# An attention block in which the output's split and transposition move from TensorE to GpSimd and DMA

### Which function is being tuned?

```python
x_n = _group_norm(x, gn_w, gn_b)
q = _conv1x1(x_n, wq, bq)
k = _conv1x1(x_n, wk, bk)
v = _conv1x1(x_n, wv, bv)
...
attn = jnp.einsum('bhqd,bhkd->bhqk', q, k) * scale
attn = jax.nn.softmax(attn, axis=-1)
out = jnp.einsum('bhqk,bhkd->bhqd', attn, v)
out = out.transpose(0, 1, 3, 2).reshape(bsz, c, h, wd)
out = _conv1x1(out, wp, bp)
return x + out
```

### Which lines change?

The jobs `o` (four fp32 transposes on TensorE, an eviction with v's bias to `oT_hi` on ScalarE, the remainder to `oT_lo` on VectorE) are gone, except for the last block of the last image, which keeps them without the bias. In their place GpSimd splits `o32` into `o_hi` and `o_lo`, and SyncE issues two transposing DMAs for each block. v's bias is taken through the projection once at the start and added to the projection's bias (`bias_y`). Two jobs are placed in other slots: "var" from 8 to 7, the first "y" of the second half from 7 to 8; the last image's first "y" goes behind the last slot.

```diff
-            5: ("o", 1, 1, -1), 7: ("y", 0, 1, -1), 8: ("var", 0, 0, 1), 9: ("y", 1, 1, -1), 10: ("v", 1, 0, 0),
-            12: ("v", 1, 1, 0), 14: ("o", 0, 0, 0), 17: ("k", 0, 0, 1), 18: ("k", 0, 1, 1), 19: ("q", 0, 0, 1),
-            20: ("q", 0, 1, 1), 21: ("o", 0, 1, 0), 23: ("v", 0, 0, 1), 25: ("v", 0, 1, 1), 27: ("k", 1, 0, 1),
-            28: ("q", 1, 0, 1), 29: ("o", 1, 0, 0)}
-
-    LAST_IMAGE = {31: ("y", 0, 0, 0)}
+            7: ("var", 0, 0, 1), 8: ("y", 0, 1, -1), 9: ("y", 1, 1, -1), 10: ("v", 1, 0, 0),
+            12: ("v", 1, 1, 0), 17: ("k", 0, 0, 1), 18: ("k", 0, 1, 1), 19: ("q", 0, 0, 1),
+            20: ("q", 0, 1, 1), 23: ("v", 0, 0, 1), 25: ("v", 0, 1, 1), 27: ("k", 1, 0, 1),
+            28: ("q", 1, 0, 1)}
+
+    OUTPUTS = {13: (0, 0, 0), 21: (0, 1, 0), 29: (1, 0, 0), 5: (1, 1, -1)}
...
+            def transposed(i, j, b):
+                wait(sp, s_y, 4 * (b - 1) + 2 * j + 2)
+                for dst, src, signal in ((oT_hi, o_hi, s_o_hi), (oT_lo, o_lo, s_o_lo)):
+                    wait(sp, signal, nth(i, j, b) + 1)
+                    sp.dma_start(dst[:, i, halves(j)].rearrange("p (t q) -> p t q", q=P), src[:, j, :],
+                                 transpose=True).then_inc(s_oT[j], 16)
...
                 if U is not None:
                     shift_to_row(U)
+                done = output_at(G - 1)
+                if done:
+                    transposed(*done)
                 if g == 2:
                     dup_all("k", 1, b)
...
-                if kind == "o":
-                    wait(pe, s_o32, UNITS * b + 4 * i + 2 * j + 2)
                 if kind == "y":
-                    wait(pe, s_lo["o"], nth(1, j, b) + 1)
+                    wait(pe, s_oT[j], 16 * 4 * (b + 1))
...
-                if kind == "o":
-                    for q in range(QT):
-                        last = nc.tensor.transpose(bank[:, q * P:(q + 1) * P], o32[:, j, q, :], ident[:, :])
...
+            pe.wait_ge(s_bv, 2)
+            for o in range(CT):
+                for t in range(CT):
+                    for n, (w, column) in enumerate(((w_hi, bv_hi), (w_hi, bv_lo), (w_lo, bv_hi))):
+                        last = nc.tensor.matmul(pv[:, o:o + 1], w["p"][:, t, o * P:(o + 1) * P], column[:, t:t + 1],
+                                                start=o == t == n == 0, stop=t == CT - 1 and n == 2,
+                                                skip_group_check=True)
+            last.then_inc(s_wpbv, 1)
             job("v", 0, 0, 0)
...
+            pe.wait_ge(s_bias_y, 1)
...
-            for G in range(TOTAL - LAG, TOTAL - 1):
+            weigh(TOTAL - LAG)
+            job("y", 0, 0, B - 1)
+            for G in range(TOTAL - LAG + 1, TOTAL - 1):
                 weigh(G)
             job("y", 1, 0, B - 1, mxb[0])
...
-                if kind == "o":
-                    nc.scalar.activation(oT_hi[:, i, halves(j)], bank[:, :], ACT.Identity, bias=bv_o[:, i:i + 1])\
-                      .then_inc(s_hi["o"], 1)
...
+            def split_output(i, j, b):
+
+                n = nth(i, j, b)
+                wait(pool, s_o32, 2 * (n + 1))
+                wait(pool, s_oT[j], 32 * (2 * b + i))
+                full = o32[:, j, :, :].rearrange("p q c -> p (q c)")
+                nc.gpsimd.tensor_copy(o_hi[:, j, :], full).then_inc(s_o_hi, 1)
+                wait(pool, s_o_hi, n + 1)
+                nc.gpsimd.tensor_tensor(o_lo[:, j, :], full, o_hi[:, j, :], ALU.subtract).then_inc(s_o_lo, 1)
...
                 if todo and todo[0] == "y":
                     residual(*todo[1:])
+                if output_at(G):
+                    split_output(*output_at(G))
```

More of the change, by code:

```diff
@@ L88, in attention_block @@
         bv_o = sb("bv_o", [P, CT])
+        bv_hi = sb("bv_hi", [P, CT], F16)
+        bv_lo = sb("bv_lo", [P, CT], F16)
+        bias_y = sb("bias_y", [P, CT])
         xin = sb("xin", [P, CT, HW])
@@ L127, in attention_block @@
         o32 = sb("o32", [P, 2, QT, P])
+        o_hi = sb("o_hi", [P, 2, QT * P], F16)
+        o_lo = sb("o_lo", [P, 2, QT * P], F16)
         oT_hi = sb("oT_hi", [P, CT, HW], F16)
@@ L178, in attention_block @@
         s_first_hi = {n: sem(f"s_first_hi_{n}") for n in "kq"}
-        s_hi = {n: sem(f"s_hi_{n}") for n in "kqvo"}
-        s_lo = {n: sem(f"s_lo_{n}") for n in "kqvo"}
+        s_hi = {n: sem(f"s_hi_{n}") for n in "kqv"}
+        s_lo = {n: sem(f"s_lo_{n}") for n in "kqv"}
+        s_o_hi = sem("s_o_hi")
+        s_o_lo = sem("s_o_lo")
+        s_oT = [sem(f"s_oT{j}") for j in range(2)]
+        s_bv = sem("s_bv")
+        s_wpbv = sem("s_wpbv")
+        s_bias_y = sem("s_bias_y")
         s_dup = {n: sem(f"s_dup_{n}") for n in "kq"}
@@ L219, in job_at @@
             b, g = place(G)
-            table = {**JOBS, **(FIRST_IMAGE if b == 0 else LAST_IMAGE if b == B - 1 else {})}
+            table = {**JOBS, **(FIRST_IMAGE if b == 0 else {})}
             if not 0 <= G < TOTAL or g not in table:
@@ L246, in long_at, with output_at @@
             return todo is not None and todo[0] in LONG
+        def output_at(G):
+            b, g = place(G)
+            if g not in OUTPUTS or not 0 <= b + OUTPUTS[g][2] < B or b >= B:
+                return None
+            i, j, rel = OUTPUTS[g]
+            return i, j, b + rel
         def unit(U):
@@ L436, in bank_empty @@
                     wait(pe, s_e32[kind], nth(i, j, b) + 1)
-                elif kind in "vo":
+                elif kind == "v":
                     wait(pe, s_lo[kind], nth(i, j, b) + 1)
@@ L641, in tail_y @@
                 if n == 0:
-                    pe.wait_ge(s_lo["o"], nth(0, 1, B - 1) + 1)
+                    pe.wait_ge(s_oT[1], 16 * (4 * B - 2))
                 half = quarters(n)
@@ L688, in job @@
                                          scale=QKV_SCALE / (Z_SCALE * W_SCALE)).then_inc(s_hi["v"], 1)
-                if kind == "o":
-                    nc.scalar.activation(oT_hi[:, i, halves(j)], bank[:, :], ACT.Identity, bias=bv_o[:, i:i + 1])\
-                      .then_inc(s_hi["o"], 1)
                 if kind == "y":
                     wait(act, s_out, 64 * b)
+                    wait(act, s_bias_y, 1)
                     nc.scalar.activation(y32[:, i, halves(j)], bank[:, :], ACT.Identity,
-                                         bias=vec["p"][:, i:i + 1], scale=1.0 / (O_SCALE * W_SCALE)).then_inc(s_y, 1)
+                                         bias=bias_y[:, i:i + 1], scale=1.0 / (O_SCALE * W_SCALE)).then_inc(s_y, 1)
                 if kind == "mean":
@@ L739, in tail_high @@
                 act.wait_ge(s_tail_o, n + 1)
-                nc.scalar.activation(oT_hi[:, 1, quarters(n)], bank[:, 0:2 * P], ACT.Identity, bias=bv_o[:, 1:2])\
-                  .then_inc(s_tail_hi, 1)
+                nc.scalar.activation(oT_hi[:, 1, quarters(n)], bank[:, 0:2 * P], ACT.Copy).then_inc(s_tail_hi, 1)
             def split_weights(m):
@@ L791, in low @@
                 wait(dve, s_hi[kind], nth(i, j, b) + 1)
[L792 to L800, removed]
+                nc.vector.scalar_tensor_tensor(out=v_rows(v_lo, i, j), in0=gen[:, :].rearrange("p (n d) -> p n d", d=D),
+                                               scalar=QKV_SCALE / (Z_SCALE * W_SCALE), in1=v_rows(v_hi, i, j),
+                                               op0=ALU.mult, op1=ALU.subtract).then_inc(s_lo[kind], 1)
             def p_low(G):
@@ L809, in normalise @@
                 wait(dve, s_pv, SPU * (U + 1))
+                wait(dve, s_o_lo, U // 2 - 1)
                 then(nc.vector.reciprocal(rden[:, U % 2, :], pv_v[:, :, D]))
@@ L836, in tail_low @@
                 dve.wait_ge(s_tail_hi, n + 1)
-                nc.vector.scalar_tensor_tensor(out=oT_lo[:, 1, quarters(n)], in0=bank[:, 0:2 * P], scalar=bv_o[:, 1:2],
-                                               in1=oT_hi[:, 1, quarters(n)], op0=ALU.add, op1=ALU.subtract)\
+                nc.vector.scalar_tensor_tensor(out=oT_lo[:, 1, quarters(n)], in0=bank[:, 0:2 * P], scalar=1.0,
+                                               in1=oT_hi[:, 1, quarters(n)], op0=ALU.mult, op1=ALU.subtract)\
                   .then_inc(s_tail_lo, 1)
@@ L852, in slot @@
                 todo = job_at(G - 1)
-                if early and todo and todo[0] in "vo":
+                if early and todo and todo[0] == "v":
                     low(*todo)
@@ L858, in slot @@
                     row_max(U, n)
-                if not early and todo and todo[0] in "vo":
+                if not early and todo and todo[0] == "v":
                     low(*todo)
@@ L916, in _ @@
             split_weights(3)
+            dve.wait_ge(s_col_sc, 4)
+            nc.vector.tensor_copy(bv_hi[:, :], bv_o[:, :]).then_inc(s_bv, 1)
+            dve.wait_ge(s_bv, 1)
+            nc.vector.tensor_tensor(bv_lo[:, :], bv_o[:, :], bv_hi[:, :], ALU.subtract).then_inc(s_bv, 1)
             for j in range(MXJ - 1):
@@ L920, in _ @@
             row_out(0)
-            for j in range(4):
```

(11 more changed lines are left out.)

### What did one profiled run look like?

How to read it: one execution, slowest core, us unless ns; L and a number is a source line. 1 busy time by engine, 2 the same in 40 slices (tenths; PEclk the granted TensorE clock), 3 DMA queues, 4 the chain that set the end, 5 groups by cost and what they waited for, 6 DMA issues and landing times.

```text
span 399.6 us, 11221 instructions
## 1 busy us (share of the span) xinstructions
PE 373.9 (94%) x4673; PEld 235.4 (59%) x4673; DVE 311.2 (78%) x540; ACT 312.5 (78%) x367; POOL 233.6 (58%) x189
## 2 busy tenths in 40 slices
PE   2997999999999999899999999899999999999977
PEld 1632666557665666557665567556765556556654
DVE  4778888878887969868877987867878687899553
ACT  1838799878887889978887789978788787888850
POOL 5135764685477664877377666767465754349520
PEclk9999999999999999999999999999999999999999
DMA  6063600143300701124210611004230441200002
GB/s 211 16 160 89 159 3 2 54 127 87 108 2 18 196 3 54 54 87 112 83 41 2 155 59 54 2 2 96 66 107 2 93 122 54 97 12 2 2 3 105
DMA packets 14697, 26.97 MB, mean 67 GB/s; under 512 B 2476, under 2 KB 4792, under 8 KB 14648
## 3 DMA queue, kind: packets, MB, share of 16 engines
q1 hardware_dynamic: 14624, 26.26, 23.5%
q10 hardware_dynamic: 24, 0.01, 0.0%
HBM read 9.44 MB, written 4.19 MB: 34 GB/s over the span
## 4 chain that ended last, share of the span: by engine, by line
PE 69%; DVE 16%; ACT 6%; issue 4%; DVEq 2%; DMA 1%; POOL 1%; POOLq 1%; SPq 0%
PE gen L451 15%; PE st L527 10%; PE mx L505 10%; PE st L528 10%; DVE mx L774 7%; PE pv L545 6%; PE pv L548 6%; PE pv L547 6%; DVE p_lo L804 5%; PE st L451 2%; ACT xin L725 2%; ACT st L709 2%; DVEq L769 2%; PE gen L491 1%; ACT p_hi L706 1%
## 5 line engine op out<-in xcount | busy, mean ns | idle before, releaser
L774 DVE TENSOR_REDUCE mx<-mx 128x1 f32<-128x512 f32 x256 | 170.9, 685 | 26.0 <-PE mx L505 23.1
L976 POOL TENSOR_TENSOR p_lo<-p,p_hi 128x1024 f16<-128x1024 f32 x63 | 134.1, 2128 | 89.1 <-ACT p L709 89.1
L706 ACT ACTIVATE p_hi<-st 128x1024 f16<-128x1024 f32 x128 | 131.1, 1024 | 59.2 <-PE st L528 58.2
L545 PE MATMUL pv<-v_hi,p_hi 128*128 128x65 f16 x1024 | 105.7, 194 | 3.0 <-DVE o L811 2.5
L548 PE MATMUL pv<-v_hi,p_lo 128*128 128x65 f16 x1024 | 105.8, 194 | 0.0
L547 PE MATMUL pv<-v_lo,p_hi 128*128 128x64 f16 x1024 | 105.8, 193 | 0.0
L545 PEld LDWEIGHTS pv<-v_hi,p_hi 128*128 128x128 f16 x1024 | 94.5, 98 | 12.2 <-issue 5.5
L547 PEld LDWEIGHTS pv<-v_lo,p_hi 128*128 128x128 f16 x1024 | 93.7, 98 | 13.0
L527 PE MATMUL st<-q_twice,k_both 128*128 128x512 f16 x256 | 97.0, 379 | 4.5 <-DVE p_lo L804 3.0
L528 PE MATMUL st<-q_max,k_one 65*128 65x512 f16 x256 | 97.2, 380 | 0.0
L548 PEld LDWEIGHTS pv<-v_hi,p_lo 128*128 128x128 f16 x1024 | 93.8, 97 | 0.0
(11 more groups left out here) (159 smaller groups left out, 501.4 us busy)
## 6 DMA issues: line engine op xcount, KB each, us to landing
xres<-in_x_dram SPq DMA_DIRECT2D x4, 1024.0 KB, 4.8
q_twice<-st_hi_q SPq DMA_DIRECT2D x28, 128.0 KB, 2.4
out_dram<-y SPq DMA_DIRECT2D x14, 256.0 KB, 2.4
xin<-in_x_dram SPq DMA_DIRECT2D x6, 512.0 KB, 3.4
k_both<-st_hi_k SPq DMA_DIRECT2D x16, 128.0 KB, 2.3
k_one<-st_hi_k SPq DMA_DIRECT2D x16, 128.0 KB, 2.4
k_both<-st_lo_k SPq DMA_DIRECT2D x16, 128.0 KB, 2.4
q_max<-st_lo_q SPq DMA_DIRECT2D x14, 128.0 KB, 2.4
```

The costliest lines, as they stand in the source:

```text
L545: nc.tensor.matmul(pv_v[:, q, :], hi, vh, start=k == 0 and q == 0, stop=False, skip_group_check=True)
L706: nc.scalar.activation(p_hi[:, G % PR, :, :], scores, ACT.Exp, scale=SM_SCALE / M_SCALE)
L774: nc.vector.reduce_max(mx8[:, U % 2, tile, part:part + 1], mxb[(MXJ * U + j) % 2][:, :], AX.X)\
L976: nc.gpsimd.tensor_tensor(p_lo[:, G % PR, :, :], p_full(G), p_hi[:, G % PR, :, :], ALU.subtract)\
```

### How fast was the old version?

| | before |
|---|---|
| median of 3 runs | 401.78 us (401.6 to 401.89) |
| profiled execution | 401.39 us, its span 399.6 us |
| TensorE matmuls busy | 373.9 us (94%) |
| VectorE, ScalarE busy | 311.2 us, 312.5 us (78% each) |
| GpSimd busy | 233.6 us (58%) |
| DMA queue of SyncE | 26.26 MB, 23.5% of the 16 engines' span |

### What was predicted before the run?

The steady part was taken as bound by TensorE, with 69% of the chain of waits. Sum: 401.8 - 6.6 (transposes) - 1 (relief) + 1 (GpSimd) + 0.7 (start) + 1 (DMA waits) = 396.9 us; predicted 397 us, range 394 to 405 us.

### What happened to the run time?

Run time went down by 1.0%.

| | before | after |
|---|---|---|
| median of 4 runs | 401.83 us (401.6 to 402.07) | 397.92 us (396.85 to 398.48) |
| profiled execution | 401.39 us, span 399.6 us | 398.07 us, span 396.2 us |
| TensorE matmuls busy | 373.9 us | 368.2 us |
| VectorE, ScalarE busy | 311.2, 312.5 us | 303.2, 304.6 us |
| GpSimd busy | 233.6 us (58%) | 258.9 us (65%) |

The ratio is 0.9899 with a 95% interval of 0.9877 to 0.9921: the change takes 3.9 us off.

What follows compares the result with a forecast made beforehand.

Steps and rivals of the forecast that it cites:

- The transposes: TensorE's queue: 15 jobs of four fp32 transposes removed, 0.44 us each, give back 6.6 us.
- One for one: Steady part: what leaves TensorE's queue shortens the slots by as much, as long as nothing new makes TensorE wait.
- The relief of ScalarE and VectorE: Evictions of 0.69 us and remainders of 0.74 us removed, 10.4 and 11.1 us; only 1 us counted as gain.
- both engines mostly wait for TensorE: Reason given for counting only 1 us for the work removed from ScalarE and VectorE.
- GpSimd's 27 us: Added casts and subtracts on GpSimd, 58% busy; mostly hidden, remainders of p due four slots later; 1 us counted.
- The start: Before the slots: 12 one-column matmuls, two small VectorE operations and a wait add about 0.7 us.
- The waits for the DMAs: SyncE's queue: at a plain copy's 2.4 us, slot 8's projection and q's copies arrive in time; 1 us allowed.
- The way to the other side: Transposes hold SyncE's queue several times longer; q's copies and slot 8 late, 3 us at seven places; slower 0.28.
- Half of the 21 us: Half of the loss from late q copies and slot 8's projection hits: 405 us, against 417 us at worst.

### Why was the prediction right, and which of its terms were not?

The forecast was 397 us, the measured time 397.92 us. The main cause is shown: the change takes work from two engines, TensorE and VectorE, that set the pace in turn. With the transposes alone put back on TensorE the kernel took 402.49 us, 4.6 us more; with the evictions alone put back on ScalarE and VectorE it took 401.8 us, 3.9 us more. Against these 8.5 us stands a new wait, the projection in slot 8 for the transposing DMAs: with the two projections of slots 8 and 9 moved to 10 and 11, behind a job of v, the kernel took 394.86 us, 3.1 us less. By the intervals of the ratios each of these differences is good to about 1 us. The other 1.5 us between 8.5 - 3.1 and the measured 3.9 were not measured by themselves. The two gains overlap by about 0.2 us an image (in the first image they are 1.24 and 1.05 us alone and 2.11 us together), and the start is later.

Term by term:

- The transposes were to give back 15 x 0.44 = 6.6 us. Mis-sized: 4.6 us. "One for one" was the flaw: a block does take 0.44 us of TensorE wherever it stands, but a block gives that back only where TensorE has the chain. Put back in slot 5 of the second image, the 0.44 us appear in slot 6 and are gone in slot 7, because VectorE's row maxima decide there, and of the last image's own three blocks two cost at most 0.1 us.
- The relief of ScalarE and VectorE was counted as 1 us, since "both engines mostly wait for TensorE". This is the step that failed: 3.9 us. The sentence is false of slots 14 to 16, where VectorE runs p's remainder, two row maxima and the normalisation with no idle time between, and the output's remainder stood in that row for 0.66 us. TensorE waited 0.5 us for the second row maximum in each image; the wait is gone in the changed kernel, is still gone with only the transposes put back, and returns with the evictions.
- GpSimd's 27 us were counted as 1 us. TensorE's wait for its remainders is 1.0 us before and after, so no cost of it shows.
- The start was counted as 0.7 us, a term that no row had priced. The bias's way through the projection costs about 0.3 us. The first exponent is 0.99 us later, but the other 0.69 us come with a later landing of x; whether the change has a part in that, one trace of the kernel before cannot tell.
- The waits for the DMAs were counted as 1 us, because a plain copy's 2.4 us would let slot 8 find its data. Mis-sized: 3.1 us by the run with the projections moved, 2.6 us by the starts of slots 7 to 9 of the three images. The landing is nearly that (2.5 us); the time in the queue is not: 1.24 us for each transposing DMA where a plain copy takes 0.5 to 0.6, in a queue where the pair can only start behind the shift row. With plain copies in their place, and the output so left untransposed, the kernel took 394.71 us and the wait was absent: at the price that the forecast assumed, slot 8 does find its data. The Trainium skill ("Advanced Engine Details and Errata", X-Bar Transpose (TRN2)) says that transposing DMAs are as fast as regular ones on this chip. For the landing the trace nearly agrees (2.5 against 2.1 us for the same tile), for the issue it does not. Of the 1.1 us by which the second of the pair lands later behind its shift row, about 0.7 us are the first one's longer hold of the queue and 0.4 us the landing.
- The way to the other side, that transposing DMAs hold the queue for several times a plain copy and cost some 3 us at each of seven places, was the right mechanism at too high a price: they hold it for about twice a plain copy, and slot 8 of three images lost 0.7 to 1.1 us each. Of the copies of q behind them one came late, by 0.58 us, in the profiled execution, and the kernels with transposes or evictions put back, which have the same order of DMAs there, show no such delay. Half of the 21 us would also have made about 406 us by the forecast's own terms, not 405, and so a time outside its range.

That the number came out within 1 us is in part luck, as the errors nearly cancel: the 397 us stand on a gain from TensorE that was 2.0 us too high and a loss to the DMAs that was 1.6 to 2.1 us too low, against a relief of ScalarE and VectorE that was 2.9 us too low. That TensorE's transposes give time back and that the DMAs' queue takes some of it was right; that the evictions are nearly free was not.

### What carries over to other kernels?

An engine's idle total says little of what its relief is worth; look at the stretches in which its instructions stand side by side with no idle time, and count what leaves those. A DMA's price has two parts, the time to landing and the time it holds the queue that issues it; put the consumer behind both, and behind whatever stands ahead in that queue. When a job is moved to make room for a wait, check who holds its PSUM bank in the new place.

### What did the hardware show that was not expected?

- A transposing DMA of 128 KB from SyncE holds the queue for 1.24 us (median of 15), a plain one of the same tile for 0.5 to 0.6 us (medians). By the queue's totals a transposing DMA makes 544 packets (30944 against 14624 before, over 30 of them) and a plain copy of the same tile 144; whether the packets are what holds it is not shown.
- VectorE reading two fp32 operands from SBUF stood still while GpSimd worked on two tensors: an instruction that takes 0.74 us with an operand from PSUM took up to 2.55 us, and in 13 of 15 places it ended 0.54 or 0.55 us after the GpSimd instruction that had begun before it. The Trainium skill ("SBUF — State Buffer", SBUF: two separate sides) says that a VectorE operation with two SBUF inputs and a GpSimd operation that reads SBUF exclude each other for a whole instruction; the trace agrees in these 13 places. In one it does not: beside a GpSimd TENSOR_SCALAR, which reads one tensor from SBUF, VectorE took its 0.74 us and GpSimd its usual 2.86 us.
- A new wait can cost twice, but need not. With the projections of slots 8 and 9 moved to 9 and 11, TensorE waited 2.11 us without a matmul in each of three images. After the first of these waits the granted clock was 0.50, the lower of TensorE's two levels (1.2 GHz), for some 3 us, and the projection took 2.54 us; after the other two it was 1.00, and the projection took 1.46. In the changed kernel, with the waits in slot 8, it stays at 1.00.
